# Row scale and mix: X and the result in one pair of slots, initial in one, ScalarE and GpSimd mixing two rows of eight

### What is the reference?

```python
def reference(initial, X, alphas, bias):      # initial, X: 16384 x 2048 f32
    scale = X @ alphas                         # alphas: 2048 x 1
    return initial * scale + X + bias          # bias: 2048
```

### Which lines change?

X gets two full slots of eight rows (64 KB in each partition) and the result is written over it and stored from it; initial has one slot. Per tile the queue gets X(n), once the store of tile n - 2 has landed, then the store of n - 1 and initial(n), both once all mixes of n - 1 are done. VectorE takes all eight dot products, GpSimd shifts rows 0 to 4 and VectorE rows 5 to 7. Rows 0 and 1 are mixed without VectorE: ScalarE multiplies initial by the dot product in place and GpSimd adds it to X; VectorE mixes rows 2 to 7. The first and the last tile are stored in three pieces; in the last, initial is issued ahead of the store of tile 14.

```diff
--- before.py
+++ after.py
@@ -6,10 +6,11 @@
 F32 = mybir.dt.float32
 PARTITIONS = 128
-HALF_ROWS = 4
-HALVES = 2
-DVE_SHIFTS = 2
+ROWS = 8
+POOL_SHIFTS = 5
+POOL_MIXES = 2
 SLOTS = 2
 BANK = 512
 SPRAY = 16
@@ -24,17 +25,17 @@
     B, D = X.shape
-    ROWS = HALVES * HALF_ROWS
     TILE_ROWS = PARTITIONS * ROWS
     TILES = B // TILE_ROWS
     BANKS = D // BANK
     PASSES = TILES // SLOTS
     LAST = TILES - 1
-    POOL_SHIFTS = HALF_ROWS - DVE_SHIFTS
-    ROW_ORDER = list(range(DVE_SHIFTS, HALF_ROWS)) + list(range(DVE_SHIFTS))
-    LAST_PIECES = [(0, HALF_ROWS), (HALF_ROWS, HALF_ROWS + 2), (HALF_ROWS + 2, ROWS)]
+    PIECES = [(0, POOL_MIXES), (POOL_MIXES, POOL_SHIFTS), (POOL_SHIFTS, ROWS)]
+    FIRST_ROWS = ROWS // 2
     assert B % TILE_ROWS == 0 and D % BANK == 0 and D % SPRAY == 0 and TILES % SLOTS == 0
     assert 2 * BANKS <= 8 and PASSES > 2
@@ -45,10 +46,10 @@
         def sem(name):
             return ctx.enter_context(nc.semaphore(name))
-        x_halves = sbuf("x_halves", [PARTITIONS, HALVES, HALF_ROWS, D])
-        init_tiles = sbuf("init_tiles", [PARTITIONS, SLOTS, ROWS, D])
+        x_tiles = sbuf("x_tiles", [PARTITIONS, SLOTS, ROWS, D])
+        init_tile = sbuf("init_tile", [PARTITIONS, ROWS, D])
         bias_all = sbuf("bias_all", [PARTITIONS, D])
-        scales = sbuf("scales", [PARTITIONS, HALVES, HALF_ROWS])
+        scales = sbuf("scales", [PARTITIONS, SLOTS, ROWS])
         ones = sbuf("ones", [1, PARTITIONS])
         alphas_all = ctx.enter_context(nc.psum_tensor("alphas_all", [PARTITIONS, D], F32))
@@ -57,7 +58,7 @@
         PART = D // SPRAY
-        staging = init_tiles[0:1, SLOTS - 1].rearrange("p r d -> p (r d)")
+        staging = x_tiles[0:1, SLOTS - 1].rearrange("p r d -> p (r d)")
         alphas_row = staging[:, 0:D]
         bias_row = staging[:, D:D + SPRAY * (PART + PAD)].rearrange("p (a d) -> p a d", a=SPRAY)[:, :, 0:PART]
@@ -65,20 +66,21 @@
         ones_ready = sem("ones_ready")
         alphas_spread, bias_spread = sem("alphas_spread"), sem("bias_spread")
         bias_ready = sem("bias_ready")
-        x_loaded = [sem(f"x_loaded{h}") for h in range(HALVES)]
-        init_loaded = [sem(f"init_loaded{s}") for s in range(SLOTS)]
+        x_loaded = [sem(f"x_loaded{s}") for s in range(SLOTS)]
+        second_loaded = sem("second_loaded")
+        init_loaded = sem("init_loaded")
         stored = [sem(f"stored{s}") for s in range(SLOTS)]
         last_stored = sem("last_stored")
-        dotted = [[sem(f"dotted{h}_{r}") for r in range(HALF_ROWS)] for h in range(HALVES)]
-        shifted = [[sem(f"shifted{h}_{r}") for r in range(HALF_ROWS)] for h in range(HALVES)]
-        mixes_done = sem("mixes_done")
+        dotted = [sem(f"dotted{r}") for r in range(ROWS)]
+        shifted = [sem(f"shifted{r}") for r in range(ROWS)]
+        scaled = [sem(f"scaled{r}") for r in range(POOL_MIXES)]
+        dve_mixed, pool_mixed = sem("dve_mixed"), sem("pool_mixed")
         def tile_of(dram, n):
             return dram[bass.ds(n * TILE_ROWS, TILE_ROWS), :].rearrange("(p r) d -> p r d", p=PARTITIONS)
-        def half(h):
-            return slice(h * HALF_ROWS, (h + 1) * HALF_ROWS)
         def bank_of_row(row, b):
             parts = BANK // PART
@@ -90,52 +92,67 @@
         def _(sp):
-            def load_x(n, h):
-                sp.dma_start(x_halves[:, h], tile_of(X, n)[:, half(h)]).then_inc(x_loaded[h], DMA_DONE)
-            def load_init(n, s):
-                sp.dma_start(init_tiles[:, s], tile_of(initial, n)).then_inc(init_loaded[s], DMA_DONE)
-            def wait_mixes(n, h):
-                sp.wait_ge(mixes_done, n * ROWS + (h + 1) * HALF_ROWS)
+            DVE_MIXES = ROWS - POOL_MIXES
+            def load_x(n, s):
+                sp.dma_start(x_tiles[:, s], tile_of(X, n)).then_inc(x_loaded[s], DMA_DONE)
+            def load_init(n):
+                sp.dma_start(init_tile[:], tile_of(initial, n)).then_inc(init_loaded, DMA_DONE)
+            def wait_mixes(n):
+                sp.wait_ge(dve_mixed, n * DVE_MIXES + DVE_MIXES)
+                sp.wait_ge(pool_mixed, n * POOL_MIXES + POOL_MIXES)
             def store(n, s):
-                sp.dma_start(tile_of(out, n), init_tiles[:, s]).then_inc(stored[s], DMA_DONE)
-            load_x(0, 0)
-            load_init(0, 0)
-            load_x(0, 1)
+                sp.dma_start(tile_of(out, n), x_tiles[:, s]).then_inc(stored[s], DMA_DONE)
+            def store_pieces(n, s, done):
+                for first, after in PIECES:
+                    if after <= POOL_MIXES:
+                        sp.wait_ge(pool_mixed, n * POOL_MIXES + after)
+                    else:
+                        sp.wait_ge(dve_mixed, n * DVE_MIXES + after - POOL_MIXES)
+                    sp.dma_start(tile_of(out, n)[:, first:after], x_tiles[:, s, first:after]).then_inc(done, DMA_DONE)
+            def wait_stored(k, s):
+                sp.wait_ge(stored[s], (k + (len(PIECES) - 1 if s == 0 else 0)) * DMA_DONE)
+            sp.dma_start(x_tiles[:, 0, 0:FIRST_ROWS], tile_of(X, 0)[:, 0:FIRST_ROWS]).then_inc(x_loaded[0], DMA_DONE)
+            sp.dma_start(x_tiles[:, 0, FIRST_ROWS:], tile_of(X, 0)[:, FIRST_ROWS:]).then_inc(second_loaded, DMA_DONE)
+            load_init(0)
             sp.wait_ge(bias_spread, BANKS)
-            load_init(1, 1)
-            wait_mixes(0, 0)
-            load_x(1, 0)
-            wait_mixes(0, 1)
-            store(0, 0)
             load_x(1, 1)
-            with sp.Fori(1, PASSES) as k:
-                for s in range(SLOTS):
-                    n = k * SLOTS + s
-                    wait_mixes(k * SLOTS + (s - 1), 0)
-                    load_x(n, 0)
-                    sp.wait_ge(stored[s], k * DMA_DONE)
-                    load_init(n, s)
-                    wait_mixes(k * SLOTS + (s - 1), 1)
-                    load_x(n, 1)
-                    store(k * SLOTS + (s - 1), (s - 1) % SLOTS)
-            for first, after in LAST_PIECES:
-                sp.wait_ge(mixes_done, LAST * ROWS + after)
-                sp.dma_start(tile_of(out, LAST)[:, first:after],
-                             init_tiles[:, LAST % SLOTS, first:after]).then_inc(last_stored, DMA_DONE)
-            for s in range(SLOTS):
-                sp.wait_ge(stored[s], len(range(s, LAST, SLOTS)) * DMA_DONE)
-            sp.wait_ge(last_stored, len(LAST_PIECES) * DMA_DONE)
+            store_pieces(0, 0, stored[0])
+            load_init(1)
+            def tile(k, s):
+                n = k * SLOTS + s
+                wait_stored(k, s)
+                load_x(n, s)
+                wait_mixes(k * SLOTS + (s - 1))
+                store(k * SLOTS + (s - 1), (s - 1) % SLOTS)
+                load_init(n)
+            with sp.Fori(1, PASSES - 1) as k:
+                for s in range(SLOTS):
+                    tile(k, s)
+            tile(PASSES - 1, 0)
+            last_slot = LAST % SLOTS
+            wait_stored(PASSES - 1, last_slot)
+            load_x(LAST, last_slot)
+            wait_mixes(LAST - 1)
+            load_init(LAST)
+            store(LAST - 1, (LAST - 1) % SLOTS)
+            store_pieces(LAST, last_slot, last_stored)
+            wait_stored(PASSES, 0)
+            sp.wait_ge(stored[1], (PASSES - 1) * DMA_DONE)
+            sp.wait_ge(last_stored, len(PIECES) * DMA_DONE)
         @block.tensor
         def _(pe):
@@ -161,48 +178,50 @@
                 for s in range(SLOTS):
                     tiles = k * SLOTS + (s + 1)
-                    loads = k * (SLOTS * DMA_DONE) + (s + 1) * DMA_DONE
-                    for h in range(HALVES):
-                        dve.wait_ge(x_loaded[h], loads)
-                        for i, r in enumerate(ROW_ORDER):
-                            if i:
-                                dve.wait_ge(dotted[h][ROW_ORDER[i - 1]], tiles)
-                            nc.vector.tensor_tensor_reduce(
-                                out=products[:], in0=x_halves[:, h, r], in1=alphas_all[:], scale=1.0,
-                                scalar=0.0, op0=ALU.mult, op1=ALU.add,
-                                accum_out=scales[:, h, r:r + 1]).then_inc(dotted[h][r], 1)
-                        for r in range(DVE_SHIFTS):
-                            nc.vector.tensor_tensor(x_halves[:, h, r], x_halves[:, h, r], bias_all[:],
-                                                    ALU.add).then_inc(shifted[h][r], 1)
-                        dve.wait_ge(dotted[h][ROW_ORDER[-1]], tiles)
-                        dve.wait_ge(shifted[h][DVE_SHIFTS - 1], tiles)
-                        if h == 0:
-                            dve.wait_ge(init_loaded[s], k * DMA_DONE + DMA_DONE)
-                        for r in range(HALF_ROWS):
-                            if r == DVE_SHIFTS:
-                                dve.wait_ge(shifted[h][HALF_ROWS - 1], tiles)
-                            row = init_tiles[:, s, h * HALF_ROWS + r]
-                            nc.vector.scalar_tensor_tensor(
```

(49 more changed lines are left out.)

### What does the profiler show before the change?

One profiled execution on the slowest core, in us unless ns is written; L12 is line 12 of the kernel. 1 busy time (PEld: TensorE's weight loads), 2 busy tenths in 40 slices (PEclk: granted clock), 3 DMA queues, 4 the chain that ended last, 5 costly groups with the idle time before them and its releaser, 6 DMA issues.

```text
span 936.7 us, 964 instructions
## 1 busy us (share of the span) xinstructions
PE 14.0 (1%) x16; PEld 5.1 (1%) x16; DVE 792.9 (85%) x449; ACT 3.6 (0%) x5; POOL 287.1 (31%) x68
## 2 busy tenths in 40 slices
PE   5000000000000000000000000000000000000000
PEld 2000000000000000000000000000000000000000
DVE  2989899998897888978889798896988979889793
ACT  1000000000000000000000000000000000000000
POOL 1323333331233312333123332133321333213330
DMA  9999999999999999999999999999999999999998
GB/s 404 448 402 440 438 420 420 435 444 439 425 427 430 448 425 439 423 434 442 434 420 432 435 437 439 442 413 437 449 420 437 442 416 441 445 425 430 427 439 355
DMA packets 9539, 402.68 MB, mean 430 GB/s; under 512 B 1073, under 2 KB 1089, under 8 KB 1089
## 3 DMA queue, kind: packets, MB, share of 16 engines
q1 hardware_dynamic: 9504, 402.66, 99.6%
q10 hardware_dynamic: 34, 0.02, 0.0%
HBM read 268.45 MB, written 134.22 MB: 430 GB/s over the span
## 4 chain that ended last, share of the span: by engine, by line
DVE 46%; DMA 46%; issue 4%; PE 1%; DVEq 1%; SPq 0%; ACT 0%
DMA x_halves<-in_r_X_dram 46%; DVE products L173 18%; DVE init_tiles L191 15%; DVE x_halves L178 13%; PE alphas_all L145 1%; PE products L149 1%; DVE scales L173 1%; DVEq L41 0%; DMA init_tiles<-in_L_rec_alphas_dram 0%; DVEq L160 0%; SPq L94 0%; ACT bias_all L217 0%; DVEq L183 0%; SPq L104 0%; DVEq L185 0%
## 5 line engine op out<-in xcount | busy, mean ns | idle before, releaser
L204 POOL TENSOR_TENSOR x_halves<-x_halves,bias_all 128x2048 f32<-128x2048 f32 x64 | 286.9, 4503 | 621.6 <-DVE scales L173 621.6
L173 DVE CUSTOM_DVE_ANT_0 products<-x_halves,alphas_all 128x2048 f32<-128x2048 f32 x128 | 293.8, 2296 | 82.8 <-DMA x_halves<-in_r_X_dram 63.1
L191 DVE SCALAR_TENSOR_TENSOR init_tiles<-init_tiles,scales,x_halves 128x2048 f32<-128x2048 f32 x128 | 292.4, 2346 | 46.1 <-DMA init_tiles<-in_r_initial_dram 43.8
L178 DVE TENSOR_TENSOR x_halves<-x_halves,bias_all 128x2048 f32<-128x2048 f32 x64 | 203.9, 3225 | 0.0
L173 DVE DVE_READ_ACCUMULATOR2_ANT scales<- 128x1 f32 x128 | 17.9, 140 | 0.0
L145 PE MATMUL alphas_all<-init_tiles,ones 1*128 1x512 f32 x8 | 7.2, 1072 | 2.4 <-DMA init_tiles<-in_L_rec_alphas_dram 2.4
L149 PE MATMUL products<-init_tiles,ones 1*128 1x512 f32 x8 | 7.0, 1056 | 0.0
L149 PEld LDWEIGHTS products<-init_tiles,ones 1*128 1x128 f32 x8 | 2.7, 332 | 4.2 <-issue 3.6
L145 PEld LDWEIGHTS alphas_all<-init_tiles,ones 1*128 1x128 f32 x8 | 2.5, 325 | 5.5 <-issue 5.5
L217 ACT COPY bias_all<-products 128x512 f32<-128x512 f32 x4 | 2.3, 585 | 11.5 <-PE products L149 11.5
L217 ACT ACT_TABLE_LOAD x1 | 1.3, 1283 | 1.9 <-issue 1.9
## 6 DMA issues: line engine op xcount, KB each, us to landing
x_halves<-in_r_X_dram SPq DMA_DIRECT2D x32, 4096.0 KB, 29.5
out_dram<-init_tiles SPq DMA_DIRECT2D x1, 4096.0 KB, 29.4
out_dram<-init_tiles SPq DMA_DIRECT2D x2, 2048.0 KB, 13.5
init_tiles<-in_r_initial_dram SPq DMA_DIRECT2D x16, 29.0
out_dram<-init_tiles SPq DMA_DIRECT2D x15, 51.7
init_tiles<-in_L_rec_alphas_dram ACTq DMA_DIRECT2D x1, 8.0 KB
init_tiles<-in_L_rec_bias_dram ACTq DMA_DIRECT2D x1, 8.0 KB, 7.0
```

Of the source, the lines that this page charges most:

```text
L173: nc.vector.tensor_tensor_reduce(out=products[:], in0=x_halves[:, h, r], in1=alphas_all[:], scale=1.0, scalar=0.0, op0=ALU.mult, op1=ALU.a ...
L178: nc.vector.tensor_tensor(x_halves[:, h, r], x_halves[:, h, r], bias_all[:], ALU.add).then_inc(shifted[h][r], 1)
L191: nc.vector.scalar_tensor_tensor(out=row, in0=row, scalar=scales[:, h, r:r + 1], in1=x_halves[:, h, r], op0=ALU.mult, op1=ALU.add).then_in ...
L204: nc.gpsimd.tensor_tensor(x_halves[:, h, r], x_halves[:, h, r], bias_all[:], ALU.add).then_inc(shifted[h][r], 1)
```

### What were the times without the change?

| | |
|---|---|
| median of 3 runs | 938.08 us (937.91 to 938.29) |
| the profiled execution | 938.53 us |
| its span | 936.7 us |
| VectorE busy | 792.9 us (85%) |
| GpSimd busy | 287.1 us (31%) |
| large transfers, share of 16 DMA engines | 402.66 MB, 99.6% |
| chain that ended last | DVE 46%, DMA 46% |
| the alphas load: issued, first matmul that uses it | 0.75 us, 2.43 us |

### Faster or slower?

Run time went up by 8.2%.

The changed kernel takes 1014.87 us (median; 1014.72 to 1014.92) against 938.29 us (937.91 to 938.78) for the kernel before on the same chip: a ratio of 1.0817 (95% interval 1.0802 to 1.0832), 76.6 us more. The forecast was 1022 us, with 980 to 1050 us as its range.

What follows compares the result with a forecast made beforehand. The prediction took the transfers to bound the kernel and summed 938 us before, 80 us for 14 tiles with a queue dry for 5.7 us each, and 4 us for tile 0 to 1022 us, range 980 to 1050 us.

Steps and rivals of the forecast that it cites:

- The transfers bound the kernel: Whole kernel: the queue's share is already 99.6%, the bytes stay the same, so only an empty queue would cost time.
- dot products and shifts fit under the store and initial: Each tile: dots and shifts (19.5 + 12 us) are covered by the store and the load of initial.
- the two engines block each other: Mixing of each tile: VectorE's mixes with two SBUF inputs and GpSimd's adds take turns; one shift before lost 1.9 us.
- The dry time per tile: Tiles 1 to 14: the queue is empty for 3.7 us plus about 2 us, so 5.7 us, up to 7 us.
- The mixing: Each tile: six VectorE mixes and two GpSimd adds in turns, 14.1 + 9.0 = 23.1 us against a 19.4 us load.
- Issue and landing: Each tile's transfers: landing and issue add about 2 us to the dry queue, an estimate from alphas.
- The first tile: Tile 0: adds about 4 us, as its shifts on both engines collide too.
- The last tile's mixes hide under the store of tile 14: Last tile: its mixes are covered by store(14), with no term for them in the sum.
- The other side: Each tile: mixes end about 16 us after landing, queue never empties, 936 us; faster by over 0.2% was given 0.07.

### Why the forecast held: two engines that take turns

**The main cause.** VectorE's mix reads two operands from SBUF, and so does GpSimd's add. In this kernel they did not run at the same time: one stood still until the other's instruction was over. The change puts both in the one stretch of each tile that the transfers wait for. Its six mixes on VectorE last 22.17 us, some of them 6.6 us in place of 2.34. When one operand of VectorE's mix was read from PSUM (alphas in place of the shifted X, which leaves X and the bias out of six rows of eight) and nothing else changed, the six mixes took 13.64 us beside the same two adds, and the kernel took 943.24 us in place of 1014.87: some 71 of the 76.6 us. The Trainium skill says the same in "SBUF — State Buffer", section "Who interferes with whom": a VectorE instruction with two SBUF inputs contends with a GpSimd instruction that reads SBUF, one with at most one SBUF input (outside the 2-port perf modes) does not, and the port pair that the two engines share is an exclusive lock. The trace agrees, with 6.6 us against 2.34 for the mix with two SBUF inputs, and 2.35 us at most for that with one.

**The transfers bound the kernel; what counts is whether the queue runs dry.** Right. The bytes stayed at 402.66 MB, and from 439 to 443 us of the changed kernel no packet is recorded while VectorE mixes. The period rose from 58.1 to 63.6 us. The blocking alone does not make the loss, it needs this order too: there is only one transfer, the next X of 19.4 us, to cover the mixing of a tile, since both the store and the next initial wait for all eight mixes. With all eight mixes on VectorE and none of GpSimd's adds beside them, 18.19 us of mixing, the order still lost 18.6 us to the kernel before. That dot products and shifts fit under the store and initial was right too: VectorE stood idle for 10.29 us before initial landed.

**That the two engines block each other, read from the trace before.** Right, with a small slip: what was taken for one GpSimd add from 406.48 to 415.45 us is two adds of 4.5 us. The overlap with VectorE's bias add that began at 413.42 us is 2.03 us either way.

**The dry time per tile, forecast at 5.7 us.** It was 5.5 us (63.6 - 58.1), and 14 x 5.5 = 77 us is the loss. It came this close partly by luck, as two small errors nearly cancel: the mixing was put 0.9 us too long, issue and landing 0.7 us too short. The mixing was forecast as 14.1 + 9.0 = 23.1 us and measured 22.17. The sum of durations was a little too much, since adjacent mixes follow each other in 2.28 us (9.14 us for four), and an add of 4.5 us cost VectorE (22.17 - 13.64) / 2 = 4.27 us net: 13.64 + 2 x 4.27 = 22.2. Issue and landing were estimated at 2 us; in the changed kernel a store put into the empty queue at 442.44 us had landed by 464.53 us, 22.1 us for a transfer of 19.4, so 2.7 us with the next instruction's own delay in it.

**The first tile, forecast at about 4 us more.** This term was sized wrong: it was close to nothing. The load of X for tile 2, which waits for the store of tile 0, went out at 82.19 us, and at 82.10 us in the kernel with the PSUM operand. That kernel is 5.6 us above the kernel before in all, 4.7 of which lie in the period of the other tiles, so that at most about 1 us is left for the first tile. The shifts did collide (VectorE's three took 16.46 us in tile 0), but over the first 82 us the queue moved 421 GB/s in the changed kernel and 422 in the one with the PSUM operand: it did not run dry. So of the 7 us by which the forecast of 1022 us was high, some 4 are this term and 3 the dry time (80 us against 77). With three rows of eight mixed off VectorE the same load went out at 86.15 us; there the 4 us did appear.

**The last tile's mixes hide under the store of tile 14.** Held closely enough with the two rows of the change: behind the issue of the last load of X the kernel ran 104.4 us. Five transfers of 19.4 us were still to come (initial and the store of tile 14; X, initial and the store of tile 15), and with one dry time of 5.5 us they make 102.4. With three rows mixed off VectorE it did not hold: the 104.4 us became 111.2 us, 1.9 us of it for the longer period and the rest at the tail.

**The other side: no blocking between a mix and an add, 936 us.** This is what the kernel with the PSUM operand plays through, at 943.24 us. So even without blocking between mixes and adds the new order did not win anything: it comes out 5.6 us (0.6%) above the kernel before.

**What stays open.** Of those 5.6 us, some 4.7 come from the period (58.4 against 58.06 us, over 14 tiles). The bias adds on both engines still block each other there. The order of loads and stores, the runs of 64 KB for X, and the one slot for initial were not tried one by one, so none of them is named as the reason.

### What carries over to other kernels?

Before work is moved from VectorE to GpSimd, look where in time it will land: if VectorE then runs instructions with two SBUF operands, add the two engines' times instead of taking the longer. Here each row handed to GpSimd for relief (4.5 us there, 2.28 us saved) made the stage 2 us longer, and leaving all eight rows on VectorE was 58.6 us faster than the change. And in a kernel bound by its transfers, compare the longest stretch in which nothing new can be issued with what lies in the queue at its start: 22.2 us of mixing plus 2.7 us of landing and issue against one load of 19.4 us is the 5.5 us that each tile lost.

### What did the runs show of the hardware that was not expected?

- The two engines alternate at the ends of instructions when both have work: behind its first add GpSimd stood still for 2.04 us, about the length of a single mix of VectorE (6.54 us in place of 4.50), then had its turn. Neither was kept waiting for the other's whole series. Waiting is recorded as busy time of the instruction (mixes of 6.6 us, a busy sum that rises from 292.4 to 345.4 us with a quarter fewer mixes), so it shows as a spread between minimum and maximum and not as idle time.
- The queue's share of 16 engines does not tell small dry stretches: with all rows on VectorE it was 99.0% in a kernel that was 18.6 us slower than one with 99.6%. 99.0% of its 954.6 us span are 945 us of packet time, against 933 us (99.6% of 936.7) for the same bytes before; the period of a tile (59.4 against 58.1 us) shows the loss plainly.
